# Shared expert moved ahead of the routed experts, with the second norm and the router inside its tiles

### What is the reference?

```python
h = h + _L0_ffn_ref(_layernorm(h, axis=-1), ...)        # 5120 tokens of D = 512

def _L0_ffn_ref(hidden_states, gate_w, gate_up_proj, down_proj, shared_gate_w, shared_up_w, shared_down_w, shared_expert_gate_w):
    E = 8; K = 2; I = 192; IS = 1024
    h = hidden_states.reshape(-1, Dd)
    shared = silu(h @ shared_gate_w.T) * (h @ shared_up_w.T) @ shared_down_w.T
    shared_out = jax.nn.sigmoid(h @ shared_expert_gate_w.T) * shared
    logits = h @ gate_w.T
    probs = jax.nn.softmax(logits, axis=-1)
    topk_w, topk_idx = jax.lax.top_k(probs, K)
    topk_w = topk_w / jnp.sum(topk_w, axis=-1, keepdims=True)
    cw = jnp.sum(jax.nn.one_hot(topk_idx, E, dtype=h.dtype) * topk_w[..., None], axis=1)
    gu = jnp.einsum('td,efd->tef', h, gate_up_proj)
    g, u = jnp.split(gu, 2, axis=-1)
    out = jnp.einsum('tei,edi->ted', silu(g) * u, down_proj)
    partial = jnp.einsum('ted,te->td', out, cw)
    return (partial + shared_out).reshape(Bb, Ll, Dd)
```

### What was edited?

`norm_and_logits` and `slots` are gone as stages. `shared_expert` runs first: it loads `h_d`, normalises each tile while the tile before is multiplied, stores the normalised rows, computes the router's logits with a split router weight (8 matmuls of 512 columns a tile, and 4 small ones), chooses the top 2 tile by tile, and stores the eight combine weights of a token in the same row as its normalised values (520 elements). The slot table is made in the last tile, between the matmuls of its later chunks. The weights are split in the first tile. Gate and up products rotate through three PSUM banks in place of four, and the tile's output (residual and shared expert) goes straight to `out`. `routed_experts` runs last: each block picks its rows' weight out of the gathered rows, scales its result with it, and GpSimd adds the 128 rows to `out` with an indirect DMA that accumulates; one such DMA waits for the one before to land. Rows without a token go to 128 spare rows behind the output. The routed experts' weights are loaded in the shared stage, the shared expert's during tokens and attention.

```diff
+def experts(nc, t, region, plain):
...
+    XW = D + E
+
+    xn_d = nc.dram_tensor("xn_d", (N, XW), F32, kind="Internal").ap()
...
-    def norm_and_logits(ctx, LG):
...
+    def shared_expert(ctx):
...
-    def slots(ctx, slot_token, block_expert, LG):
...
+        GU = [ps(f"GU{k}", [128, NT]) for k in range(3)]
+        EXTRA = ps("EXTRA", [128, NT])
+        OUT = [ps(f"OUT{k}", [128, D]) for k in range(TT)]
+        TURN = [EXTRA, GU[1], GU[2], GU[0]]
+        LGP = EXTRA[:, 0:TT * (E + 1)].rearrange("p (a e) -> p a e", a=TT)
+        COUNT = EXTRA[:, 0:J * E].rearrange("p (j e) -> p j e", j=J)
+        TABLE = EXTRA[:, 0:BLOCKS]
...
+                def load_xn(i):
+                    sp.dma_start(xn, tile_rows(t["h1f"], i)).then_inc(xn_in, 16)
+
+                def store_xn(i):
+                    sp.wait_ge(xn_done, i + 1)
+                    sp.dma_start(tile_rows(xn_d, i)[:, :, 0:D], xn).then_inc(xn_out, 16)
+
+                load_xn(0)
+                sp.dma_start(rt_w[:, :, :], t["gateT"].rearrange("(k p) f -> p k f", p=128)).then_inc(rt_in, 16)
+                sp.dma_start(rows(t["out"], N, 128), rows(t["h1f"], 0, 128)).then_inc(spare_out, 16)
+                sp.dma_start(ed_w[:, :, :, :], t["edT"].rearrange("e (h p) d -> p e h d", p=IH)).then_inc(ed_in, 16)
+                store_xn(0)
...
+                def step(i):
+                    if not last(i):
+                        sp.wait_ge(x_psum, KD * i + KD)
+                        sp.wait_ge(xn_out, 16 * i + 16)
+                        load_xn(i + 1)
+                    at_least(sp, out_out, 16 * i)
+                    sp.dma_start(h[:, :, :], tile_rows(t["h1f"], i)).then_inc(h_in, 16)
+                    sp.wait_ge(cw_done, i + 1)
+                    sp.dma_start(tile_rows(xn_d, i)[:, :, D:], cw[:, 0, :, :]).then_inc(cw_out, 16)
+                    if not last(i):
+                        store_xn(i + 1)
+                    else:
+                        half = E // 2
+                        for m, j in enumerate((2, 3, 5, 6)):
+                            sp.wait_ge(gu_done, 2 * (SF * i + j))
+                            for e in (half - 1 - m, half + m):
+                                sp.dma_start(eg_w[:, e, :, :], t["egT"][:, e, :].rearrange("(k p) f -> p k f", p=128)
+                                             ).then_inc(eg_in, 16)
+                    sp.wait_ge(out_done, TT * i + TT)
+                    sp.dma_start(tile_rows(t["out"], i), h[:, :, :]).then_inc(out_out, 16)
...
+                    def table(groups):
+                        for g in groups:
+                            pe.wait_ge(hot_done, g + 1)
+                            for u in range(GROUP * g, GROUP * g + GROUP):
+                                mm = pe.matmul(TABLE, hot_row[:, u % UNITS, :], hot_block[:, u % UNITS, :],
+                                               start=(u == 0), stop=(u == TOP * J - 1))
+                            mm.then_inc(table_used, 1)
...
+                    pe.wait_ge(x_done, KD * i + KD)
+                    if first(i):
+                        pe.wait_ge(rt_done, 1)
+                    for k in range(KD):
+                        pe.matmul(EXTRA[:, :], rt_parts[:, k, :], x_hi[:, k, :], start=(k == 0), stop=False)
+                        mm = pe.matmul(EXTRA[:, :], rt_parts[:, k, :], x_lo[:, k, :], start=False, stop=(k == KD - 1))
+                    mm.then_inc(lgT_psum, 1)
+                    for j in range(SF):
+                        if first(i):
+                            pe.wait_ge(w_done, 2 * j + 2)
+                        for which in range(2):
+                            if which == 0 and j >= 2:
+                                pe.wait_ge(hidden_done, SF * i + j - 1)
+                            if which == 1 and j >= 1:
+                                pe.wait_ge(gated_done, SF * i + j)
+                            bank = GU[(2 * j + which) % 3]
+                            for k in range(KD):
+                                mm = parts(bank[:, :], gate_up_weight("hi", j, which, k), gate_up_weight("lo", j, which, k),
+                                           x_hi[:, k, :], x_lo[:, k, :], k == 0, k == KD - 1)
+                            mm.then_inc(gu_done, 1)
+                        if j == 0:
+                            pe.wait_ge(lgT_done, i + 1)
+                            for a in range(TT):
+                                mm = pe.matmul(LGP[:, a, :], lgT[:, 128 * a:128 * a + 128], pick_sum[:, :],
+                                               start=True, stop=True)
+                            mm.then_inc(lg_psum, 1)
...
+                        if last(i) and j >= 5:
+                            if j == 5:
+                                pe.wait_ge(place_done, 1)
+                            table((2 * (j - 5), 2 * (j - 5) + 1))
+                        if j:
+                            down(j - 1)
+                    if not last(i):
+                        pe.wait_ge(xn_done, i + 2)
+                        pe.wait_ge(lg_done, i + 1)
+                        turn(i + 1, range(0, 1))
+                        pe.wait_ge(hidden_done, SF * i + SF - 1)
+                        turn(i + 1, range(1, 2))
+                        pe.wait_ge(hidden_done, SF * i + SF)
+                        turn(i + 1, range(2, KD))
+                    down(SF - 1)
+                    if last(i):
+                        table((GROUPS - 2, GROUPS - 1))
+                schedule(pe, step)
...
+                def split(j):
+                    act.activation(chunk("hi", j), chunk("lo", j, plain), ACT.Copy).then_inc(w_hi_done, 1)
+                    act.activation(down_chunk("hi", j), down_chunk("lo", j, plain), ACT.Copy).then_inc(w_hi_done, 1)
...
+                def hot(groups):
+
+                    for g in groups:
+                        if g >= 2:
+                            dve.wait_ge(table_used, g - 1)
+                        for u in range(GROUP * g, GROUP * g + GROUP):
+                            k, j, s = u // J, u % J, u % UNITS
+                            dve.tensor_scalar(hot_row[:, s, :], col_no[:, :], slot_row[:, k, j:j + 1], None, ALU.is_equal)
+                            ins = dve.tensor_scalar(hot_block[:, s, :], col_no[:, 0:BLOCKS], slot_block[:, k, j:j + 1],
+                                                    token_no[:, j:j + 1], ALU.is_equal, ALU.mult)
+                        ins.then_inc(hot_done, 1)
...
+                split(0)
...
+                statistics(0)
+                normalise(0)
+                rest(0)
+
+                def step(i):
+                    for j in range(SF):
+                        c = SF * i + j
+                        dve.wait_ge(th_done, c + 1)
+                        at_least(dve, hid_done, c)
+                        dve.scalar_tensor_tensor(hidden[:, :], th[:, :], 1.0, GU[2 * j % 3][:, :], ALU.add,
+                                                 ALU.mult).then_inc(gated_done, 1)
+                        dve.wait_ge(gated_done, c + 1)
+                        dve.wait_ge(gu_done, 2 * c + 2)
+                        dve.tensor_tensor(hidden[:, :], hidden[:, :], GU[(2 * j + 1) % 3][:, :],
+                                          ALU.mult).then_inc(hidden_done, 1)
+                        if first(i) and j + 1 < SF:
+                            split(j + 1)
+                        dve.wait_ge(hid_hi_done, c + 1)
+                        dve.tensor_tensor(hid_lo[:, j % 2, :], hidden[:, :], hid_hi[:, j % 2, :].bitcast(F32),
+                                          ALU.subtract).then_inc(hid_done, 1)
+                        if j == 0:
+                            exponents(i)
+                        if j == 1:
+                            choices(i)
+                        if not last(i):
+                            if j == 2:
+                                statistics(i + 1)
+                            if j == 3:
+                                normalise(i + 1)
+                        else:
+                            if j == 2:
+                                upto, place = totals(i)
+                            if j == 3:
+                                ends = places(i, upto, place)
+                            if j == 4:
+                                experts_of_blocks(i, ends)
+                            if j >= 4:
+                                hot((2 * (j - 4), 2 * (j - 4) + 1))
+                    if not last(i):
+                        rest(i + 1)
+
+                    dve.wait_ge(h_in, 16 * i + 16)
+                    dve.wait_ge(down_done, SF * i + SF)
+                    for a in range(TT):
+                        dve.scalar_tensor_tensor(h[:, a, :], OUT[a][:, :], shared_gate[:, a:a + 1], h[:, a, :],
+                                                 ALU.mult, ALU.add).then_inc(out_done, 1)
+                    if last(i):
+                        tables(i)
+                schedule(dve, step)
...
```

(256 more changed lines are left out.)

529 lines of the change are left out of this document (207 added, 322 removed).

### Where does the old version spend its time?

How to read it: one execution, slowest core, us unless ns; L and a number is a source line. 1 busy time by engine, 2 the same in 40 slices (tenths; PEclk the granted TensorE clock), 3 DMA queues, 4 the chain that set the end, 5 groups by cost and what they waited for, 6 DMA issues and landing times. The chain is left out here.

```text
span 3539.5 us, 45425 instructions
## 1 busy us (share of the span) xinstructions
PE 3148.7 (89%) x13030; PEld 1764.5 (50%) x13031; DVE 2219.8 (63%) x3980; ACT 1985.3 (56%) x3227; POOL 341.9 (10%) x578
## 2 busy tenths in 40 slices
PE   5888888888888888888888886959999899999998
PEld 2333333333333333333333332955555578888886
DVE  4788777788788788888878875563332233344334
ACT  4888777788788888887888874203332211111111
POOL 0000000000000000000000000202222211112111
PEclk9999888999999999999999997559999999999999
DMA  4000000000000000000000001603433312113111
GB/s 131 21 20 17 23 15 23 17 20 23 20 18 23 20 20 20 23 20 17 23 20 17 23 20 45 210 10 127 133 128 107 111 65 104 60 60 109 68 60 48
DMA packets 105814, 180.55 MB, mean 51 GB/s; under 512 B 28954, under 2 KB 42603, under 8 KB 105260
## 3 DMA queue, kind: packets, MB, share of 16 engines
q1 hardware_dynamic: 92332, 135.96, 11.6%
q0 software_dynamic: 13440, 44.05, 3.8%
HBM read 112.17 MB, written 67.80 MB: 51 GB/s over the span
## 5 line engine op out<-in xcount | busy, mean ns | idle before, releaser
L296 PE MATMUL Y<-xs,conv_w 128*128 128x512 f32 x1028 | 537.8, 648 | 128.2 <-ACT xs L448 112.4
L325 PE MATMUL Z<-pair,w 128*64 128x400 f32 x2048 | 439.7, 529 | 91.3 <-ACT pair L455 91.3
L596 DVE TENSOR_TENSOR pair<-hT 128x800 f32<-128x800 f32 (+1 forms) x384 | 481.5, 1281 | 4.3 <-ACT hT L471 0.4
L455 ACT ACTIVATE pair<-pair,vectors 128x800 f32<-128x800 f32 (+1 forms) x384 | 445.9, 1177 | 1.9 <-DVE pair L596 0.4
L296 PEld LDWEIGHTS Y<-xs,conv_w 128*128 128x128 f32 x1028 | 183.8, 199 | 420.8 <-ACT xs L448 212.2
L1419 ACT ACTIVATE region<-ffn_GU 128x512 f32<-128x512 f32 x80 | 47.9, 599 | 534.9 <-PE ffn_GU L1367 485.6
L462 ACT ACTIVATE r<-Z,vectors 128x400 f32<-128x400 f32 x512 | 289.6, 590 | 43.1 <-PE Z L325 33.4
L325 PEld LDWEIGHTS Z<-pair,w 128*64 128x64 f32 x2048 | 113.9, 137 | 391.6 <-ACT pair L455 231.1
L1454 DVE TENSOR_TENSOR ffn_hid_lo<-region,ffn_hid_hi 128x512 fp32r<-128x512 f32 x80 | 55.4, 693 | 373.9 <-ACT ffn_hid_hi L1429 373.9
L301 PE MATMUL Y<-xc,conv_w 128*128 128x512 f32 x514 | 266.9, 601 | 0.0
L1188 PE MATMUL ffn_RGU<-region,ffn_x_T 128*128 x704 | 258.2, 489 | 1.5 <-ACT ffn_x_T L1212 1.5
(11 more groups left out here) (193 smaller groups left out, 5414.8 us busy)
## 6 DMA issues: line engine op xcount, KB each, us to landing
y_d<-ffn_y SPq DMA_DIRECT2D x88, 256.0 KB, 2.4
sim_d<-sim_rows SPq DMA_DIRECT2D x64, 200.0 KB, 1.9
idx_all<-idx_d SPq DMA_DIRECT2D x64, 200.0 KB, 2.5
h_d<-h SPq DMA_DIRECT2D x64, 160.0 KB, 2.0
ffn_h_in<-h_d SPq DMA_DIRECT2D x40, 256.0 KB, 2.8
xn_d<-ffn_xn SPq DMA_DIRECT2D x40, 256.0 KB, 2.1
region<-xn_d SPq DMA_DIRECT2D x10, 1024.0 KB, 9.4
region<-h_d SPq DMA_DIRECT2D x10, 1024.0 KB, 11.5
```

The lines of the kernel that those rows point to most:

```text
L296: pe.matmul(Y[:, 0:D], conv_w[:, l, m, :], xs[:, 2 * m:2 * m + D], start=(m == 0), stop=False)
L325: mm = pe.matmul(Z[c % 2][PG * m:PG * m + PG, 0:CW], w2[:, :], pair[:, c, :, HALF * m:HALF * m + HALF], start=True, stop=True)
L455: act.activation(pair[:, lo:hi, :, :], pair[:, lo:hi, :, :], ACT.Relu, bias=b1).then_inc(pair_done, hi - lo)
L596: dve.tensor_tensor(pair[:, lo:hi, :, :].rearrange("p c i j -> p (c i) j"), hT[:, CH * lo:CH * hi].unsqueeze(2).to_broadcast(shape), hT[:, ...
```

### How long did it take before?

| | |
|---|---|
| median of 3 runs | 3542.33 us (3530.87 to 3543.61) |
| the profiled execution | 3542.47 us, its span 3539.5 us |
| PE busy | 3148.7 us (89%) |
| DVE busy | 2219.8 us (63%) |
| ACT busy | 1985.3 us (56%) |
| POOL busy | 341.9 us (10%) |
| DMA | 180.55 MB, mean 51 GB/s |

### What did the forecast say?

TensorE was taken to bound every stage but the slot stage, bound by VectorE's chain. The terms summed as 3542 - 178 + 25 + 32 + 20 - 5 + 30 = 3466 us, with a range of 3425 to 3560 us.

### Faster or slower?

New time over old: 1.0101, so slower.

The changed kernel takes 3576.56 us (median of 4 runs, 3565.85 to 3591.16) against 3542.97 us for the kernel before: a ratio of 1.0101, 95% interval 1.0052 to 1.0149. It is slower by 1%, where 2% faster was forecast.

A forecast was written before the change was run, and what follows sets the result against it.

The forecast's parts named there:

- Removal of the stages for the second norm and for the slot table: Norm stage (104 us) and slot stage (74 us) leave the path: 178 us less.
- Router inside the tiles of the shared expert: Shared stage: 8 matmuls of 0.23 us and 4 small ones a tile, ten times, add 25 us.
- Shared weights split into high and low parts in the first tile: First tile of the shared stage, with its slow start: the split adds about 12 us.
- Start of the first tile: Shared stage: the first tile waits for a 1 MB load, its norm and its transposes, adding 20 us.
- Table of the token behind each row, made in the last tile: Last tile of the shared stage: the table's matmuls, at full clock in place of half, add about 20 us.
- Accumulating scatter: Routed stage: landing 4.5 us plus 0.8 us to next issue, 5.3 us a block against 5.0, adding 30 us.
- a way to end slower: Routed stage: scatter landing after some 6 us, 6.8 us a block, 130 us more, about 3596 us; slower had chance 0.13.
- The wait between the two stages: Between the shared and routed stages: the wait of 15 us stays, so the sum does not change.
- A shorter end: Closing gathers and adds of the shared stage give way to a shorter end: 5 us less.

### Why the forecast of 2% faster became 1% slower

The kernel is slower because the routed blocks (128 gathered rows each, run through one expert) went from 5.0 us each, bound by TensorE, to 6.05 us each, bound by a chain of accumulating scatters, the indirect DMAs that add a block's rows to the output: each of 88 waits for the one before to land (4.8 us after its issue), and GpSimd needs another 1.2 us to issue the next. The routed stage grew from 440.6 to 549.5 us, which outweighs the 87 us that the new order gains elsewhere. Three runs show it. With the accumulation taken out of the scatters, wait kept, the landing fell to 2.8 us, the blocks to 5.0 us and the kernel to 3476 us, 0.978 of the kernel before. With the wait relaxed to the scatter before the last, and the landing as long as ever (5.1 us), blocks took 5.4 us. With nothing changed but GpSimd's 0.19 us copy of the row numbers moved ahead of the wait, the routed stage took 44 us less and the kernel 3520 us, 0.993 of the kernel before.

The forecast was 3466 us, added up from the steps below. Of the 111 us by which it missed, the routed stage made 79 (109 us more in place of 30) and the slot table 23. Step by step:

- **Removal of the stages for the second norm and for the slot table, 178 us: right.** They took 181 us of the span before, and the shared stage now starts right behind the token stage.
- **Router inside the tiles of the shared expert, 25 us: right in kind, measured 30.** The two groups below are transposes of TensorE in the last nine tiles, before (16 a tile) and after (the 4 of a tile's first slice); the two times at the end are the first and the last start. The last tile's own first transpose starts at 3454.6 before and 2885.8 after. A tile takes (3454.6 - 2901.6) / 8 = 69.1 us before and (2885.8 - 2308.5) / 8 = 72.2 us after, so about 3 us a tile and 30 in all.

```profile
L1357 PE MATMUL ffn_GU<-ffn_ident,region x144: 270/272/273, 2901.6 to 3456.3; 128*128 128x128 f32 x144
```

```profile
L932 PE MATMUL ffn_EXTRA<-ffn_ident,ffn_stage x36: 270/272/273, 2308.5 to 2886.1; 128*128 128x128 f32 x36
```

- **Shared weights split into high and low parts in the first tile, 12 us: right.** The first tile took 2308.5 - 2221.0 = 87.5 us, 15 more than the next, where the first tile before took 2 more. Of this TensorE waited 7.8 us for VectorE's low parts.
- **Start of the first tile, 20 us: near, measured 15** (last token store at 2205.8, first transposes at 2221.0).
- **Table of the token behind each row, made in the last tile, 20 us: undersized, measured 43** (without the table that stretch fell from 128.0 to 85.1 us). The price was taken from TensorE's 160 records at full clock. Three of their four groups of 40 ran at half clock and behind a wait: in the last tile,

```profile
L966 PE MATMUL ffn_EXTRA<-ffn_hot_block,ffn_stage 128*128 128x88 f32 x160 | 31.2, 385 | 12.2 <-DVE ffn_hot_block L1229 12.2
```

```profile
2940.00:2950.00 10.00, 4.69 (x22) 4.05 (x21) 9.85 (x39) 0.02 (x1) 0.00 (x0) 0.79 0.48 157
2950.00:2960.00 10.00, 10.00 (x40) 9.09 (x40) 2.54 (x8) 0.00 (x0) 0.00 (x0) 0.53 0.01 2
```

  TensorE was idle for half of the first 10 us, waiting for one-hot tiles (VectorE makes them at 0.6 us a unit: 47.6 us in all), and the granted clock was 0.53 in the next 10, about its lower level of 1.2 GHz. Each of the three groups behind a wait (3.5 to 5.3 us) took 8.8 to 8.9 us; the fourth, without one, took 4.6 us. The large matmuls right behind those three paid for that, too: at first they ran at 0.63 us a record in place of 0.40.
- **Accumulating scatter, 0.3 us a block beyond TensorE's 5.0, 30 us in all: the step that failed; measured 1.05 us a block, and 109 us for the stage.** The mechanism (serial landings against TensorE's period) was the right one, but both sizes were too small: the landing was put at 4.5 and is 4.8 us, the way from landing to issue at 0.8 and is 1.2 us. The forecast named a way to end slower, a landing of some 6 us and so 6.8 us a block; the landing stayed far below that, and 6.05 us a block was enough. The sum sits just above TensorE's 5.0 us, so every 0.1 us is worth 9 us, and the 0.75 us missed made 66. Issue was put at 1.0 us and is 1.6 us. The range, up to 3560 us, was too narrow for a term so sensitive.
- **The wait between the two stages, 15 us, stays: about right.** TensorE idles 7.8 us there in front of the first gathered rows, where it idled 8.9 us for its first tile before.
- **A shorter end, 5 us less: wrong.** From TensorE's last matmul to the end of the span it is 15.2 us (from 3553.9), where it was 13.0 before (from 3526.5). Within the routed stage, the last scatters still have to land one after the other: after its last transposes it needs 25 us (3544.0 to 3569.1), where it needed 8 before (2812.1 to 2820). This is the rest of the 109 us: 88 x 1.05 = 92, and 17.

Of the 1.05 us a block, not all is the wait: with two scatters in flight 0.65 us came back (6.05 to 5.4; that run scattered to other output rows, and with these rows and one scatter at a time a block took 6.3 us). From 3100 to 3400 us, landings of the scatter are 83% of the changed kernel's chain; with two in flight TensorE's matmuls are 79% and the gather's landings 10%. For the other 0.4 us the trace offers a reading that was only argued: GpSimd works in order, the next gather stands behind the scatter's 1.6 us and a copy grown to 0.76 us, and lands late (TensorE's weight loads for the transposes waited 12.6 us in 300 for it with two scatters in flight). Plain scatters, which shorten the issue, the copy and both landings, remove this part as well, so the two can't be told apart further by these runs.

That an accumulating scatter must wait at all is not shown by any run here; the Trainium skill, DMA: Bandwidth & Descriptors, section "Rules for kernel authors", says that an accumulating DMA reads its destination and writes it later, with nothing to hold the bytes in between, so the earlier one's semaphore has to be waited for. For the plain scatter, the same page of the Trainium skill, section "Anatomy of one DMA — SWDGE (gpsimd) path", has a fit of 2.0 us plus the bytes over 436,000 per us, by which 256 KB would take an estimated 2.6 us; the run without the accumulation has 2.8 us, near it, and 3.4 us for its gathers of about the same size. The accumulating scatter measured 4.8 us.

### What carries over to other kernels?

A read-add-write DMA that has to be serialised is a stage of its own in the pipeline: work out its price as the landing plus everything between landing and next issue, and compare that with the period of the engine that bounds the loop. When the two are near, a tenth of a microsecond counts once a block; put into that gap only what depends on the landing (one copy moved out of it gave 44 us back here). Small matmuls tucked between large ones are cheap only if their operands are ready; if TensorE waits for them, they and the large ones behind them can run at half clock, as three of the table's four groups did here.

### What did the hardware show that was not expected?

- An indirect scatter of 128 rows of 2 KB takes 1.02 us to issue and 2.8 us to land; with accumulation 1.61 us and 4.8 us.
- Beside accumulating scatters, a GpSimd copy of 128 x 1 numbers right behind the issue took 0.76 us, against 0.20 us beside plain ones, and a gather 4.0 us to land, against 3.4 us.
- Moving a copy of 0.19 us out of a chain shortened it by more than the copy: the gap between the fence (a tiny GpSimd operation) and the issue, 0.52 us a block in the changed kernel, fell to as little as 0.16 us in some. Why was not tried.
